# A chain of attention and feed-forward blocks: values in 32-key tiles with two copies, heads' components adjacent, one normalise per attention

## What was changed

Values: instead of four matmuls of 128 keys' tokens and all 16 heads, each 64-key block takes four matmuls of 32 keys and the eight heads that belong to the partitions on which they land; one copy for each half of the partitions then fills `vals`, two instead of four. Normalise: the two halves of the head pairs are turned and divided together at the end of an attention (two banks of `pool` at once, one reciprocal, one multiplication), not one of them during the attention. Layout of q and k: a head's eight components are adjacent, where they were 16 elements apart; this holds for the weights, the squares' sums, the scaling and the scratch, which now keeps a row's six parts together. The outputs `y_a` and `y_b` have the half of the head pairs outermost, and what reads them goes through a rearranged view. The loop over an attention is split into a generator of scores and one of weighed sums, several generators yield more often, and the slots in the table are repeated so that every step stays at the slot it had.

```diff
-        "half_norm": [29.9],
-        "middle_front": [37, 38.7, 45, 48, 57.5, 58.5, 62.3, 65, 70, 70.8],
+        "middle_front": [37, 37, 38.7, 45, 45, 48, 57.5, 58.5, 62.3, 65, 70, 70.8],
...
-        scratch = {n: nc.dram_tensor("scratch_" + n, (PRODUCTS, P, T), BF16, kind="Internal").ap()
+        scratch = {n: nc.dram_tensor("scratch_" + n, (P, PRODUCTS, T), BF16, kind="Internal").ap()
...
             for r in range(2):
                 for s in range(2):
-                    a = to.rearrange("c (d r g s i) -> c r s d g i", r=2, g=GROUPS, s=2, i=2)
-                    z = of.rearrange("c (g s i h d) -> c h s d g i", g=GROUPS, s=2, i=2, h=2)
+                    a = to.rearrange("c (r g s i d) -> c r s g i d", r=2, g=GROUPS, s=2, i=2)
+                    z = of.rearrange("c (g s i h d) -> c h s g i d", g=GROUPS, s=2, i=2, h=2)
...
             def middle_front(self, b):
-                yield from self.normalise(b, "a", 1)
+                yield from self.normalise(b, "a")
...
             def values(self, b, a):          # Tensor
-                for k in range(NT):
-
-                    last = self.product(ps[:, P * k:P * k + P], xnT_of(n, b)[:, 1 + P * k:1 + P * (k + 1)], heads)
-                    if k == NT // 2 - 1:
+                for blk in range(NB):
+
+                    for c in range(0, P, 32):
+                        key = 1 + BLK * blk + c % BLK
+                        last = eng.matmul(ps[c:c + 32, BLK * blk:BLK * blk + BLK], xnT_of(n, b)[:, key:key + 32],
+                                          heads[:, c // BLK], start=True, stop=True)
+                    if blk == NB // 2 - 1:
                         yield
...
             def normalise(self, b, a):       # Tensor
                 if a == "a":
-                    ps, freed = place["ya", b, g]
+                    ps, freed = place["ya", b]
...
-                    for k in range(NT):
-                        last = eng.transpose(ps[:, P * k:P * k + P], outT["a"][g][:, P * k:P * k + P], ident[:, :])
+                    for g in range(GROUPS):
+                        q.wait_ge(S["outT_a"], GROUPS * b + g + 1)
+                        for k in range(NT):
+                            last = eng.transpose(ps[:, g, P * k:P * k + P], outT["a"][g][:, P * k:P * k + P], ident[:, :])
...
             def values(self, b, a):          # Scalar
                 for h in range(2):
-                    for odd in range(2):
-
-                        of = ps[BLK * odd:BLK * odd + BLK, :].rearrange("p (t h a d) -> p h t a d", h=2, a=PAIRS, d=D)
-                        eng.activation(vals[a][BLK * h:BLK * h + BLK, odd:NB:2, :, 16 * h:16 * h + D], of[:, h],
-                                       ACT.Copy).then_inc(S["vals_" + a], 1)
+
+                    half = slice(BLK * h, BLK * h + BLK)
+                    eng.activation(vals[a][half, :, :, 16 * h:16 * h + D],
+                                   ps[half, :].rearrange("p (t a d) -> p t a d", a=PAIRS, d=D),
+                                   ACT.Copy).then_inc(S["vals_" + a], 1)
...
             def normalise(self, b, a):       # Vector
-                eng.reciprocal(rden[a][g][:, :].rearrange("p (k h) -> p k h", k=k),
+                eng.reciprocal(rden[a][:, :].rearrange("p (k h) -> p k h", k=k),
                                sums[:, :, :, D]).then_inc(S["rden_" + a], 1)
...
                 eng.tensor_tensor(
                     to, sums[:, :, :, 0:D],
-                    rden[a][g][:, :].rearrange("p (k h o) -> p k h o", k=k, o=1).to_broadcast([P, k, h, D]),
+                    rden[a][:, :].rearrange("p (k h o) -> p k h o", k=k, o=1).to_broadcast([P, k, h, D]),
                     ALU.mult).then_inc(S["y_" + a], 1)
...
             def project_qk(self, b):         # Vector
                     last = eng.tensor_reduce(
                         ssum[:, w * half:w * (half + 1)].rearrange("p (k h) -> p k h", k=4),
-                        qk[:, two, :, :].rearrange("p k a (d h) -> p (k a) h d", d=D), axis=AX.X, op=ALU.add)
+                        qk[:, two, :, :].rearrange("p k a (h d) -> p (k a) h d", d=D), axis=AX.X, op=ALU.add)
...
             def split(self, b, n, a):        # Sync
-                    eng.dma_start(scratch[n + a][first:first + len(c)].rearrange("t r c -> r t c"),
-                                  src).then_inc(S[f"written_{n}{a}"], 16)
+                    eng.dma_start(scratch[n + a][:, first:first + len(c), :], src).then_inc(S[f"written_{n}{a}"], 16)
```

More of the change, by code:

```diff
@@ L177, in crossed, with score_steps, weigh_steps @@
     return pair % GROUP // 2
[L180 to L185, removed]
-            for u in range(1 if step[0][0] == nb // 2 else 2):
[L187 to L192, removed]
+def score_steps(nb):
+    for g in range(GROUPS):
+        for step in tiles_of_keys():
+            for u in range(1 if step[0][0] == nb // 2 else 2):
+                yield g, unit_pieces(step, u, nb)
+def weigh_steps(nb):
+    first = 0
+    for g in range(GROUPS):
+        for step in tiles_of_keys():
+            many = 1 if step[0][0] == nb // 2 else 2
+            placed = [(j, blk, k, at, first + u) for u in range(many) for k, j, blk, at in unit_pieces(step, u, nb)]
+            for blk in sorted({p[1] for p in placed}):
+                yield g, blk, [p for p in placed if p[1] == blk]
+            first += many
 class Queue:
@@ L273, in build @@
         outT = {"a": [sb(f"outT_a{g}", [P, T]) for g in range(GROUPS)]}
[L275 to L279, removed]
+        turned_b = sb("turned_b", [P, GROUPS, T])
+        rden = {n: sb(f"rden_{n}", [P, NT * HEADS]) for n in "ab"}
+        y_a = sb("y_a", [P, GROUPS, NT, C // GROUPS])
+        y_b = sb("y_b", [P, GROUPS, T // 32, 16])
         yT = sb("yT", [P, T])
@@ L358, in stages_of @@
             yield e.values(b, "a"), [max(t, end_a[1] - 2) for t in at("values_a")]
-            yield e.attend("a", b), [of_a + k - 0.5 for k in range(SLOTS)]
-            yield e.normalise(b, "a", 0), at("half_norm")
+            yield e.score("a", b), at("scores_a")
+            yield e.weigh("a", b), at("weigh_a")
             yield e.middle_front(b), at("middle_front")
@@ L365, in stages_of @@
             yield e.values(b, "b"), [max(of_b + t, end_b - 2) for t in plan["values_b"]]
-            yield e.attend("b", b), [of_b + k - 0.5 for k in range(SLOTS)]
-            yield e.normalise(b, "b", 0), [of_b + t for t in plan["half_norm_b"]]
+            yield e.score("b", b), [of_b + t for t in plan["scores_b"]]
+            yield e.weigh("b", b), [of_b + t for t in plan["weigh_b"]]
             yield e.finish(b), [of_b + t for t in plan["finish"]]
@@ L428, in build @@
         place = {}
-        last_weigh, units, weighs = {}, [0], [0]
+        last_weigh = {}
         unit_of, weigh_of = {}, {}
         ffn_before, split_before = {}, {}
+        for i, half in enumerate(halves):
+            n_units, n_weighs = len(list(score_steps(NB))), len(list(weigh_steps(NB)))
+            unit_of[half] = range(n_units * i, n_units * (i + 1))
+            weigh_of[half] = range(n_weighs * i + 1, n_weighs * (i + 1) + 1)
+            for n, (_, _, tiles) in zip(weigh_of[half], weigh_steps(NB)):
+                for *_, u in tiles:
+                    last_weigh[unit_of[half][u]] = n
         class Places(Stages):
@@ L501, in values, with score, weigh, normalise @@
             def values(self, b, a):
-                self.take(("vals" + a, b), "vals_" + a, 4 * (b + 1))
+                self.take(("vals" + a, b), "vals_" + a, 2 * (b + 1))
                 yield
                 yield
[L506 to L518, removed]
+            def score(self, a, b):
+                for n in unit_of[a, b]:
+                    self.take_two(("unit", n), "exped", n + 1)
                     yield
-            def normalise(self, b, a, g):
+            def weigh(self, a, b):
+                for _ in weigh_of[a, b]:
+                    yield
+            def normalise(self, b, a):
                 if a == "a":
-                    self.take(("ya", b, g), "y_a", 2 * b + g + 1)
+                    self.take_two(("ya", b), "y_a", b + 1)
+                yield
                 yield
@@ L546, in rsqrt, with scale_qk @@
             def rsqrt(self, b):
+                for _ in range(10):
+                    yield
+            def scale_qk(self, b):
                 yield
[L548 to L555, removed]
             def output_sum(self, b):
@@ L754, in normalise @@
-            def normalise(self, b, a, g):
+                for n, (g, pieces) in zip(unit_of[a, b], score_steps(NB)):
+                    ps, freed = place["unit", n]
+                    q.wait_free(freed)
+                    self.warm(ps[:, 0, :], "unit", b)
+                    q.wait_ge(S[f"stacked_q{a}{g}"], 32 * (b + 1))
+                    q.wait_ge(S[f"stacked_k{a}{g}"], 32 * (b + 1))
+                    if a == "a":
+                        q.wait_ge(S["ones_rows"], 4)
```

(53 more changed lines are left out.)

383 lines of the change are left out of this document (176 added, 207 removed).

## What the kernel has to compute

```python
def attn_a(x):                      # 16 heads of 8, latent size 64
    k_eff = (W_dq.T @ W_uq.T @ W_uk).reshape(16, 8, 64)
    v_eff = transpose((W_uv.T @ W_o.T).reshape(64, 16, 8), (1, 0, 2))
    c_kv = x @ W_dkv.T
    q = (x @ W_dq.T @ W_uq.T).reshape(B, T, 16, 8)
    q_lat = einsum('bqhd,hdl->bhql', q, k_eff)
    attn = softmax(causal(einsum('bhql,bkl->bhqk', q_lat, c_kv) / sqrt(8)))
    y_lat = einsum('bhqk,bkl->bhql', attn, c_kv)
    return einsum('bhql,hld->bqhd', y_lat, v_eff).reshape(B, T, 128)

def attn_b(x):                      # 16 heads of 8
    q, k, v = proj(Wq), proj(Wk), proj(Wv)
    q, k = l2norm(q), l2norm(k)
    attn = softmax(causal(einsum('bhid,bhjd->bhij', q, k) * 8.0))
    return merge_heads(einsum('bhij,bhjd->bhid', attn, v)) @ Wo

def ffn(x):
    xr, xk = mix(mu_r, x, x_prev), mix(mu_k, x, x_prev)
    return sigmoid(xr @ W_r.T) * (square(relu(xk @ W_k.T)) @ W_v.T)

x = x + attn_a(layernorm(x));  x = x + ffn(layernorm(x))
x = x + attn_b(layernorm(x));  x = x + ffn(layernorm(x))
```

## The kernel as it stood

| what | value |
|---|---|
| three timed executions | 1030.89, 1028.55, 1026.61 us |
| profiled execution, first to last instruction | 1027.0 us |
| TensorE matmul busy | 927.4 us, 90% |
| VectorE busy | 848.6 us, 83% |
| ScalarE busy | 762.6 us, 74% |
| GpSimd busy | 279.0 us, 27% |
| DMA queue of the kernel's transfers, share of 16 engines | 41.3% |
| mean granted TensorE clock, of full speed | 0.983 |

### Its profile

One profiled execution on the slowest core, in us unless ns is written; L12 is line 12 of the kernel. 1 busy time (PEld: TensorE's weight loads), 2 busy tenths in 40 slices (PEclk: granted clock), 3 DMA queues, 4 the chain that ended last, 5 costly groups with the idle time before them and its releaser, 6 DMA issues.

```text
span 1027.0 us, 43853 instructions
## 1 busy us (share of the span) xinstructions
PE 927.4 (90%) x19167; PEld 520.2 (51%) x19167; DVE 848.6 (83%) x2117; ACT 762.6 (74%) x1042; POOL 279.0 (27%) x261
## 2 busy tenths in 40 slices
PE   3788889999999999999999999999989999999797
PEld 1434545555555555554555555454545445555455
DVE  3978978999798898989898988989898987965644
ACT  2166577778877788888878788887878778888782
POOL 6101223223133132323233232323232132223211
PEclk8689999999999999999999999999999999999999
DMA  5355333356426172734527181634627071505130
GB/s 140 70 122 114 91 110 95 90 141 165 109 89 181 41 202 46 190 74 127 146 74 194 43 204 44 185 79 107 167 81 191 23 208 35 134 6 135 44 95 22
DMA packets 94384, 113.37 MB, mean 110 GB/s; under 512 B 15216, under 2 KB 81904, under 8 KB 94192
## 3 DMA queue, kind: packets, MB, share of 16 engines
q1 hardware_dynamic: 94192, 110.56, 41.3%
HBM read 55.22 MB, written 54.53 MB: 107 GB/s over the span
## 4 chain that ended last, share of the span: by engine, by line
PE 46%; DVE 29%; ACT 14%; issue 6%; DMA 2%; SPq 1%; POOL 1%; DVEq 0%; POOLq 0%; ACTq 0%
PE acc L748 17%; DVE rowmax L1105 12%; PE pool L609 10%; PE pool L731 9%; ACT prob L954 7%; PE pool L660 3%; PE pool L624 3%; DVE ssum L1227 2%; PE pool L676 2%; ACT vals_a L940 1%; DVE stats L1051 1%; DVE xn L1063 1%; ACT vals_b L940 1%; DVE rest_q L1076 1%; DVE step_r L1247 1%
## 5 line engine op out<-in xcount | busy, mean ns | idle before, releaser
L954 ACT ACTIVATE prob<-pool 128x1024 f32<-128x1024 f32 x576 | 567.9, 1034 | 111.2 <-PE pool L676 107.9
L1105 DVE TENSOR_REDUCE rowmax<-pool 128x2 f32<-128x1024 f32 (+7 forms) x480 | 357.0, 792 | 40.5 <-PE pool L676 38.4
L748 PE MATMUL acc<-prob,vals_a 128*32 128x64 f32 (+7 forms) x2048 | 164.8, 415 | 0.0
L748 PE MATMUL acc<-prob,vals_b 128*32 128x512 f32 (+7 forms) x2048 | 161.1, 413 | 3.1 <-issue 1.7
L660 PE MATMUL pool<-stack_ka,stack_qa 48*64 48x512 bf16 (+7 forms) x2048 | 116.8, 296 | 36.7 <-DVE rowmax L1105 11.8
L676 PE MATMUL pool<-mask_t,ident_b 64*64 64x128 bf16 (+1 forms) x2304 | 129.8, 213 | 1.3 <-issue 1.2
L731 PE MATMUL pool<-stack_qa,stack_ka 51*64 51x512 bf16 (+7 forms) x2048 | 109.9, 293 | 17.3 <-DVE rowmax L1105 8.3
L731 PE MATMUL pool<-stack_qb,stack_kb 48*64 48x512 bf16 (+7 forms) x2048 | 108.6, 292 | 7.8 <-DVE rowmax L1105 4.8
L1344 POOL TENSOR_TENSOR rstd<-mv,minus_half 128x4 f32<-128x4 f32 x64 | 65.5, 1023 | 151.9 <-DVE mv L1058 151.9
L660 PEld LDWEIGHTS pool<-stack_ka,stack_qa 48*64 48x64 bf16 x2048 | 43.2, 107 | 98.6 <-issue 49.8
L1356 POOL TENSOR_TENSOR parts_q<-rest_q,parts_q 128x512 bf16<-128x512 f32 x32 | 37.1, 1159 | 185.3 <-DVE parts_q L1079 185.3
(11 more groups left out here) (135 smaller groups left out, 1394.4 us busy)
## 6 DMA issues: line engine op xcount, KB each, us to landing
stack_qa<-scratch_qa SPq DMA_DIRECT2D x64, 192.0 KB, 3.9
stack_ka<-scratch_ka SPq DMA_DIRECT2D x64, 192.0 KB, 4.2
stack_kb<-scratch_kb SPq DMA_DIRECT2D x64, 192.0 KB, 4.3
stack_qb<-scratch_qb SPq DMA_DIRECT2D x64, 192.0 KB, 5.1
scratch_qa<-parts_q SPq DMA_DIRECT2D x16, 384.0 KB, 5.5
scratch_ka<-parts_k SPq DMA_DIRECT2D x16, 384.0 KB, 4.3
scratch_qb<-parts_q SPq DMA_DIRECT2D x16, 384.0 KB, 2.6
scratch_kb<-parts_k SPq DMA_DIRECT2D x16, 384.0 KB, 2.7
```

The lines of the kernel that those rows point to most:

```text
L748: last = eng.matmul(acc[32 * j:32 * j + 32, BLK * blk:T], vals[a][:, blk, GROUP * g + j, :], prob[n % NPROB][:, k, at:at + T - BLK * blk], ...
L954: eng.activation(prob[n % NPROB][:, :, :], place["unit", n][0][:, :, :], ACT.Exp, scale=scale).then_inc(S["exped"], 1)
L1105: last = eng.tensor_reduce(to, of, axis=AX.X, op=ALU.max)
```

## On the chip

Run time went up by 1.4%.

The changed kernel took 1044.18 us (median of four executions, 1039.4 to 1051.04) against 1029.72 us before: slower, with a ratio of 1.0136 (95% interval 1.0108 to 1.0164). Its profiled execution took 1039.4 us and spans 1037.6 us, 10.6 us more than the profile of before, so it is the shortest of the four; that of before, at 1027.0 us, is at the lower end of its kernel too.

The account below looks back on a forecast made before the run. No single engine was taken to bound the stretch between two attentions, though TensorE holds most of the chain. Gains of 7 + 4 + 2 less 5 gave 8 us, from 1028.5 to about 1020 us, range 1002 to 1038.

Parts of the forecast that it names:

- The gain on VectorE and ScalarE: Squares' sums 7 us, reciprocal 4 us and value copies 2 us, counted on the path: 13 us gained.
- sums of squares: VectorE's sums over 512 elements, made adjacent: 1037 to about 690 ns, 11 us of work, about 7 us counted.
- value copies: ScalarE: four copies of 379 ns become two of about 600 ns; 10 us of work over 32 attentions, 2 us counted.
- The reciprocal: VectorE: one of 352 ns goes per attention, the remaining one grows; 0.3 us saved each, 10 us work, 4 us counted.
- taking a group's share of the chain that ended last as the part that counts: For VectorE's squares' sums: 20 of the group's 32 us are on the chain, so about 7 of 11 us count.
- TensorE pays 10 us for the smaller matmuls: Values' 32 matmuls of 64 columns for 16 of 128: a quarter second price, 10 us for both attentions, 5 on path.
- The worst case: A 64-column matmul costs a 128-column one's 40 ns: TensorE pays 41 us more, nearly all on path; about 1055 us.
- The merged normalise is charged nothing: Two banks needed at once and eight transposes ahead of one reciprocal at the merged normalise: charged at nothing.
- Wider write runs into scratch change nothing: Writes into scratch in wider runs: no effect on the time expected, as stacking is done ahead.
- The rival to the slower side: Values' 64-column matmuls costing 40 ns each, about 1055 us; strongest reason for slower by over 0.5%, chance 0.23.

## Afterwards

### Why the prediction was wrong

The forecast was 1020 us, a gain of 8 us; the kernel took 1044.2 us, 1.36% more than before. **The main cause: TensorE, the engine with the largest share of the path, lost time that no operation's length accounts for, by standing without code and by an order of work that changed.** In the two traces the idle time of TensorE in runs of instructions without a semaphore rose from 4.6 to 13.5 us, each stop ending 2.2 to 3.3 us after the start of a 16 KB packet of its instruction queue, and a single swap of two steps near 100 us cost 3.9 us with 3.4 us at the lower clock behind it. Together that is 12.8 us, of a span that grew by 10.6 us. Undoing parts of the change puts the loss on two of them, the swapped order and the merged normalise.

- *The gain on VectorE and ScalarE, 13 us on the path.* The operations did become as cheap as forecast: sums of squares 687 ns (690 forecast, 1037 before), value copies 592 ns (600 forecast). The reciprocal was mis-sized: 548 ns for 64 elements against 352 ns for 32, where a saving of 0.3 us leaves about 400 ns, so it saves 156 ns per attention; the merged multiplication, which the sum didn't have, saves about 0.2 us more (692 ns for two of about 450 ns), so that this term came out by luck. VectorE's busy time fell by 16.5 us and ScalarE's by 7.4 us. The step that failed is the next one: taking a group's share of the chain that ended last as the part that counts. The freed time did not shorten the span: the exponentials' wait for TensorE rose from 107.9 to 118.5 us, and the one long stretch in which the changed kernel gains on the other, from 380 to 699 us, gives 3.5 us.
- *TensorE pays 10 us for the smaller matmuls, half of it on the path; at worst 41 us.* Too dear in both cases: 1024 trace rows of 64-column matmuls hold 20.9 us and 18.4 us for the two attentions, where 512 rows of 128 columns held 20.4 and 17.6 us, 1.3 us more together. (The worst case adds up to 1056.5 us, not 1055.) With the values put back alone the kernel still took 1.0130 times the time of before.
- *The merged normalise is charged nothing.* This missed: with everything else of the change undone, the merge alone cost 0.5% (1.0050, interval 1.0032 to 1.0068; 1.0049, 1.0029 to 1.0069, with its lost warming matmuls put back). The merge brings waits of its own: two banks are held until the later division, and TensorE's waits that the divided outputs `y_a` and `yT` end rose from 5.5 to 12.1 and 13.6 us in these two kernels (14.4 us in the changed kernel; 10.6 to 14.4 us in all eight profiles with the merge, 4.4 to 5.5 us in the three without). TensorE's waits for exponentials fell against them, from 15.3 to 7.9 and 7.1 us, so that these two nearly cancel. Waits for code grew too (7.2 and 8.6 us instead of 4.6). The lower clock is not the loss: the granted clock averages 0.983 over the five and 0.978 over the twelve executions, against 0.979 for the kernel before.
- *Wider write runs into scratch change nothing.* Only the writes were looked at. The reads of the stacks fell from runs of 4 KB to 1 KB, and the packets rose from 94384 to 118967. With such reads alone, by a padded scratch, the kernel before took 1.0090 times its time (1.0059 to 1.0120). In the changed kernel, though, undoing the layout beside the order gave nothing (1.0081 against 1.0082): that also takes back the faster sums, and the two sides weren't separated there.
- *The order was taken to be as before.* It wasn't for one sequence: the step spacing behind a held-back load went from two slots to half a slot. With that line put back, the ratio fell from 1.0136 to 1.0082 and the lag at 103 us from 3.8 us to nothing; put back beside the layout or beside the values, the line gave 0.4% both times (1.0121 to 1.0081, 1.0130 to 1.0089). The description of the change, that every step stays at the slot it had, is wrong for this sequence; the factor stands in the whole diff (`loaded + 8 + 0.5 * k` for `loaded + 8 + 2 * k`), and the excerpt left it out.
- *The rival to the slower side was the wrong one.* A slower time was given a chance of 0.23, with the price of a small matmul as its strongest reason; what made the kernel slower was the order, the merge and TensorE's waits for code.

So the loss is told in parts: 0.4 to 0.5% for the swapped order, about 0.5% for the merged normalise, and some 0.3% for layout and values together, which the intervals don't tell apart. That the waits for code fall into DMA bursts is shown: in each of the eleven profiles the DMA share averages 0.87 to 1.12 in the 2 us ahead of the packets that end them, and 0.40 to 0.45 ahead of the queue's other packets. Why the merge brings more of them is not settled. It was argued, not shown, that any shift of TensorE's work against the DMA bursts changes which refill falls into a burst. For it speaks that removing six warming matmuls from the kernel before, five of them near 118 us, cost 1.19% (1.0087 to 1.0151), with 13 of 16 us more than a hundred microseconds later, where the waits for code hold 7.0 us more than before, while the same six put back beside the merge changed nothing (1.0049 against 1.0050); and that the profiles of all ten altered kernels had more of these waits than the one of the kernel before. No run took the waits for code away alone, so their share of each kernel's loss stays open; the lower clock, with a mean granted clock of 0.975 against 0.979, costs the changed kernel, by estimate, at most some 4 us of its 14.

### What to carry to other kernels

Where one engine is busy nine tenths of the span and the others wait for it, look for its own idle time first: stops inside a run of instructions without a semaphore, beside the packets of its instruction queue and the share of the DMA engines. Compare the order of instructions on each engine before and after, also where a change says it is kept. Read a DMA's runs on both sides: a layout that widens the writes may cut the reads. And hold what one profile shows of the clock against the kernel's other executions before it is called a cause.

### What the runs showed of the hardware

- TensorE stops for code in the middle of a stage: up to 2.92 us in the changed kernel, 3.46 us with the padded scratch, with a DMA share of about 1 in the 2 us ahead of the code packet. The Trainium skill ("DMA: Bandwidth & Descriptors", section "Queues, rings and completion order") says that each DMA engine takes the queues in turn, a whole packet of one at a time; no run here shows in which turn a code packet was served, only that TensorE stood until 2.2 to 3.3 us after its start.
- Six warming matmuls less cost 14 us (1044.77 against 1030.92 us) in the kernel before, where five of them take 1.4 us; with the merged normalise they made no difference (1.0050 without, 1.0049 with).
- A sum over eight adjacent elements took 687 ns and over eight that lie 16 elements apart 1037 ns, with the same 512 elements per partition. The Trainium skill ("SBUF — State Buffer", section "Door 1: The DMA port swizzle (why `[64,N]` ≈ `[32,N]`)") says that memory lines are 16 bytes and that crossing to a new one costs; the trace agrees in direction, at 0.68 ns more per element.
- The reciprocal took 352 ns for 32 elements and 548 ns for 64: 6.1 ns for each further element.
- A trace row of a matmul of 64 float32 columns with 32 weight columns held TensorE for 20.4 ns (20.9 us by 1024), one of 128 columns 39.8 ns (20.4 us by 512); the trace has two rows for each such matmul.
